# An attention and expert layer on one core: fewer early clears, halved modulation products, the second qkv earlier, the projection weights split later

### What is the reference?

```python
mod = (_silu(L0_c) @ L0_wmod).reshape(4, 6, 1, -1)
sa, ca, ga, sb, cb, gb = (mod[:, i] for i in range(6))
ga = (2 * (ga >= 0) - 1) * jnp.maximum(jnp.abs(ga), 0.25)   # gb likewise
h = _layernorm(x) * (1 + ca) + sa
x = x + ga * attention(h, w_atten, w_proj)      # rope, causal softmax, 16 heads of 16
h = _layernorm(x) * (1 + cb) + sb
x = x + gb * moe(h, gate_w, w1, w2, w3, sw1, sw2, sw3)   # top 2 of 8 experts, and a shared one
```

### Which lines change?

The nine clears that SyncE starts at the front become six, and the other eleven are started by ScalarE at steps 0 to 20. The second half of the later modulation products is made after the second batch's `h_turn`. The second batch's `qkv1` goes from step -11 to -14, its `qk_turn0` from step -12 to -13. The piece `settle` (split of the gate and projection weights, and on SyncE the load of the first expert part) goes from step -13 to -8.

```diff
-FRONT_SECOND = {"stats": -39, "norm": -36, "h_turn": -35, "qkv0": -31, "qk_turn0": -28, "qkv1": -27, "qk_turn1": -26,
+FRONT_SECOND = {"stats": -39, "norm": -36, "h_turn": -35, "qkv0": -31, "qk_turn0": -29, "qkv1": -30, "qk_turn1": -26,
                 "stack0": -25, "stack1": -20}
...
-SETTLE = FRONT_FIRST["stack1"] + 6
+SETTLE = -8
...
-EARLY_CLEAR = 9
+EARLY_CLEAR = 6
...
                         nc.scalar.copy(h_p[0][:, :], hf).then_inc(S["h_hi"], 1)
                         if b == 1:
+                            act.wait_ge(S["mod_done"], 2)
+                            nc.scalar.copy(mod4[:, 2 * C:4 * C], ST[1][0:B, :]).then_inc(S["mod_copied"], 1)
+                        if b == 1:
                             fixed(0, 1, 1)
                             fixed(1, 1, 1)
...
                         if key == ("front", "qk_turn1", 0):
 
-                            for j in range(2):
-                                act.wait_ge(S["mod_done"], j + 1)
-                                nc.scalar.copy(mod4[:, 2 * C * j:2 * C * (j + 1)], ST[j][0:B, :])\
-                                  .then_inc(S["mod_copied"], 1)
+                            act.wait_ge(S["mod_done"], 1)
+                            nc.scalar.copy(mod4[:, 0:2 * C], ST[0][0:B, :]).then_inc(S["mod_copied"], 1)
...
-            def later_modulations():
+            def later_modulations(j):
                 pe.wait_ge(S["ld_wmod_late"], 16)
-                for j in range(2):
-                    for k in range(KC):
-                        last = M(ST[j][0:B, :], csilu[:, k, :], wstage[:, k, 2 * C * j:2 * C * (j + 1)],
-                                 start=(k == 0), stop=(k == KC - 1))
-                    last.then_inc(S["mod_done"], 1)
+                for k in range(KC):
+                    last = M(ST[j][0:B, :], csilu[:, k, :], wstage[:, k, 2 * C * j:2 * C * (j + 1)],
+                             start=(k == 0), stop=(k == KC - 1))
+                last.then_inc(S["mod_done"], 1)
...
+                if key == ("front", "h_turn", 1):
+                    later_modulations(1)
                 if name in ("qkv0", "qkv1"):
...
                     if key == ("front", "qk_turn1", 0):
-                        later_modulations()
+                        later_modulations(0)
```

### What did one profiled run look like?

The page is one execution under the profiler, slowest core; times in us unless marked ns, Lnnn a source line. Parts: engine busy times, 40 slices in busy tenths (PEclk is TensorE's granted clock), DMA queues, the critical chain, the costliest instruction groups (busy, mean ns, idle before and its releaser), DMA issues.

```text
span 282.2 us, 5521 instructions
## 1 busy us (share of the span) xinstructions
PE 224.4 (80%) x1709; PEld 184.8 (65%) x1709; DVE 195.2 (69%) x564; ACT 122.8 (44%) x283; POOL 75.7 (27%) x93
## 2 busy tenths in 40 slices
PE   6988776868978897779779779875499999999600
PEld 3562455747867786558647669774499999999500
DVE  6564866666766789776875777876368777775366
ACT  4335622342652364535456663353054555655200
POOL 6121020011101111041100620345511644544472
PEclk9999997797997999999998988999599999999955
DMA  6999723773397002721613570011252334421093
GB/s 214 341 337 336 205 85 112 227 220 132 131 248 201 2 2 85 206 85 38 193 45 108 140 192 8 0 39 59 76 163 61 93 112 123 130 60 37 6 326 114
DMA packets 29973, 37.33 MB, mean 132 GB/s; under 512 B 4068, under 2 KB 24805, under 8 KB 29946
## 3 DMA queue, kind: packets, MB, share of 16 engines
q1 hardware_dynamic: 24234, 28.89, 35.2%
q0 software_dynamic: 1872, 4.23, 4.3%
q10 hardware_dynamic: 3840, 3.86, 4.1%
HBM read 16.60 MB, written 14.86 MB: 111 GB/s over the span
## 4 chain that ended last, share of the span: by engine, by line
PE 45%; DVE 23%; DMA 10%; issue 7%; SPq 6%; ACT 5%; POOL 4%; POOLq 0%; ACTq 0%; DVEq 0%
PE ST L1124 10%; PE Y L1124 6%; PE A L1124 5%; SPq L441 4%; DVE rowmax L898 3%; PE TB L1124 3%; DMA rows<-in_wqkv 2%; PE SQ L1326 2%; PE SQ L1163 2%; PE Y L1177 2%; PE ST L1144 2%; POOL xs L523 2%; DMA arena_hi<-m_lo 2%; PE ST L1093 2%; DMA rows<-ys 2%
## 5 line engine op out<-in xcount | busy, mean ns | idle before, releaser
L898 DVE TENSOR_REDUCE rowmax<-SQ 128x2 f32<-128x256 f32 (+1 forms) x64 | 34.5, 552 | 15.5 <-PE SQ L1163 15.2
L614 ACT ACTIVATE PR<-ST 128x384 f32<-128x384 f32 x64 | 31.3, 492 | 27.1 <-PE ST L1144 24.3
L1163 PE MATMUL SQ<-arena_lo,arena_hi 126*128 126x256 f32 (+1 forms) x128 | 30.9, 330 | 0.0
L567 POOL DMA_INDIRECT ys<-V,target x23 | 22.4, 973 | 30.0 <-DVE target L1076 26.0
L1144 PE MATMUL ST<-arena_hi,arena_lo 128*128 128x256 f32 (+1 forms) x128 | 28.6, 306 | 0.0
L523 POOL DMA_INDIRECT xs<-rows,slot x16 | 17.0, 1064 | 40.9 <-DVE slot L865 37.3
L699 ACT ACTIVATE ra<-ST 128x176 f32<-128x176 f32 x39 | 12.4, 317 | 30.7 <-PE ST L1124 30.6
L535 POOL TENSOR_TENSOR ra<-ra,rb 128x256 f32<-128x256 f32 x8 | 7.7, 969 | 62.0 <-DVE rb L943 62.0
L1159 PE MATMUL SQ<-mask_b,ident_b 128*128 128x256 bf16 x64 | 19.5, 304 | 6.1 <-DVE rowmax L898 4.0
L1163 PEld LDWEIGHTS SQ<-arena_lo,arena_hi 126*128 126x128 f32 x128 | 22.4, 218 | 0.1
L1093 PE MATMUL ST<-ones_b 128*128 128x256 bf16 x64 | 18.9, 296 | 3.4 <-DMA arena_hi<-m_lo 2.1
(11 more groups left out here) (267 smaller groups left out, 665.5 us busy)
## 6 DMA issues: line engine op xcount, KB each, us to landing
wstage<-in_w SPq DMA_DIRECT2D x14, 352.0 KB
xs<-gb_bc SPq DMA_DIRECT2D x9, 520.0 KB, 9.2
xs<-gb_bc ACTq DMA_DIRECT2D x7, 520.0 KB, 4.4
PR<-xs SPq DMA_DIRECT2D x19, 130.0 KB, 2.1
arena_hi<-qk_hi SPq DMA_DIRECT2D x16, 128.0 KB, 3.0
arena_lo<-qk_hi SPq DMA_DIRECT2D x16, 128.0 KB, 3.1
spread<-mods SPq DMA_DIRECT2D x4, 384.0 KB, 3.9
wstage<-in_wmod SPq DMA_DIRECT2D x1, 1024.0 KB, 7.0
```

The costliest lines, as they stand in the source:

```text
L567: G.indirect_dma_start(out=ys[:, :], out_offset=bass.IndirectOffsetOnAxis(ap=target[:, j % XR:j % XR + 1], axis=0), in_=yrow[:, j % YR, :] ...
L614: nc.scalar.activation(PR[:, n % PSLOTS, :], ST[n % 2][:, 0:3 * P], ACT.Exp, scale=D ** -0.5)\
L898: VE.tensor_reduce(rowmax[:, t, col:col + 2], src, AX.X, ALU.max).then_inc(S["sq_free"], 1)
L1163: last = M(bk[:, e, 0:(t + 1) * P], unit(0, b, c)[0:Q_ROWS, at + t * P:at + (t + 1) * P], unit(1, b, c)[0:Q_ROWS, at:at + (t + 1) * P], st ...
```

### What were the times without the change?

| what | value |
|---|---|
| time, median of 3 runs (lowest to highest) | 283.95 us (281.47 to 284.94) |
| the profiled execution's own time | 284.3 us |
| its span | 282.2 us |
| TensorE busy | 224.4 us (80%) |
| VectorE busy | 195.2 us (69%) |
| ScalarE busy | 122.8 us (44%) |
| GpSimd busy | 75.7 us (27%) |
| mean DMA rate | 132 GB/s |

### Faster or slower?

New time over old: 1.0338, so slower.

| what | before | after |
|---|---|---|
| time, median of 10 runs each (lowest to highest) | 282.24 us (281.47 to 285.31) | 293.22 us (289.40 to 294.92) |
| ratio, 95% interval | | 1.0338 (1.0282 to 1.0395) |
| the profiled execution's own time, its span | 284.3 us, 282.2 us | 295.83 us, 293.7 us |
| TensorE, VectorE, ScalarE busy | 224.4, 195.2, 122.8 us | 228.9, 194.8, 123.1 us |
| mean DMA rate | 132 GB/s | 127 GB/s |

The kernel became 3.4% slower.

A forecast was written before the change was run, and what follows sets the result against it. The front was taken as bound by VectorE's and TensorE's order of work together with one transfer queue. First keys 2.5 to 3 us late, about half absorbed, led to 285.6 us, range 281.8 to 288.4.

The forecast's parts named there:

- the load behind the stack: In the front, first expert part loads behind second batch's stack, ending near 51.5 us; keys come 2.5 to 3 us late.
- three clears fewer stand ahead of the stacks: In the front, a removed cost: three fewer clears stand before the stack transfers; no separate size was given.
- The second qkv ahead of the first scores: In the front, 2.4 us of products delay early maxima; 1.68 us of warming products join the path; turn at 42.4 us.
- about half of this to be absorbed: In the long pipeline after the front, about half of the first keys' 2.5 to 3 us lateness would be absorbed.
- The strongest way to the other side: The removed 2.5 us of wait reaches the end and the first expert part holds up nothing, giving 281.4 us.

### Why was the prediction wrong?

The kernel became slower by 3.4% (ratio 1.0338; medians 282.24 and 293.22 us). Two causes of about equal size make most of it. First, the clears of the buffer `xs` that were taken out of the front and now run beside the third batch's stack, six transfers of q and k that TensorE waits for: with six early clears alone the kernel before took 286.61 us (ratio 1.0164, interval 1.0083 to 1.0245). With nine again the changed kernel took 289.93 us; its ratio, 1.0321, cannot be told from 1.0338, but the wait at that stack fell from 5.59 to 1.14 us. Second, the second batch's second qkv placed ahead of the row maxima: alone it took 286.89 us (1.0140, 1.0082 to 1.0198), and undone alone it left the changed kernel at 289.86 us (ratio 1.0237, with an interval that overlaps the changed kernel's). The later split of the projection weights, with the load of the first expert part behind it, is the third cause and the smallest: alone 284.36 us (1.0062, 1.0023 to 1.0100). The product of the three ratios is 1.037, inside the interval of the whole change, 1.0282 to 1.0395.

I predicted 285.6 us, in a range of 281.8 to 288.4, a rise of 1.65 us over the 283.95 us that three runs of the kernel before had given; half of the 2.5 to 3 us that I put on the front makes 1.25 to 1.5 us, so the figure stands a little above its own sum. Over ten runs each the medians lie 10.98 us apart. Point by point:

- **The direction, and the load behind the stack: right.** I said that the first part would be loaded only after the second batch's six stack transfers and that VectorE's maxima would stand behind its split. The changed kernel shows it: the load is issued at 50.59 us, lands after 3.40 us, at 53.99 us and not near the 51.5 us that I put, and VectorE waits 3.33 us. With the split two steps earlier, ahead of the stack, that wait was 0.27 us and the first exponential came at 55.04 us; it had come at 58.30 us, and at 57.79 us with nine early clears back.
- **"three clears fewer stand ahead of the stacks": the step that failed.** I counted the clears as taken away and put the place where they go at nothing; I also held that only the first 55 us matter, and this half of the loss arises at 83 to 94 us of the changed kernel. ScalarE starts the three added clears, 520 KB each, at steps 14, 16 and 18, over the third batch's stack, which the query score between the 20th and the 21st exponential waits for: the wait grew from 1.94 to 5.59 us. With six early clears alone in the kernel before it was 5.67 us, and the exponentials were level with the old ones up to the 20th and 4.16 us late at the 21st; in the front nothing came earlier (first exponential at 52.28 us, before at 51.92 us). The two streams shared the 16 DMA engines: from 78.2 to 84.8 us the queue that carries the stack took 45.3% of their time and the queue of the clears 51.4%, in the kernel before 90.2% and 11.2%. With eleven clears still on ScalarE but none at steps 14 to 18, the wait was 0.96 us, so it is the place and not ScalarE's time; that kernel took 287.87 us. The Trainium skill says in "Trainium Kernel Development and Optimization", section Key Constraints, that DMAs issued from SyncE, ScalarE and GpSimd run on the same 16 DMA engines and interleave, and that issuing from several engines only saves the sequencer's issue time. The trace agrees, with a landing of 5.31 us in place of 3.85 us for the same stack transfer.
- **The second qkv ahead of the first scores: mechanism right, size too small.** I put the second batch's last turn at 42.4 us against 42.03 us. In the changed kernel it started at 44.31 us, with this order alone at 46.81 us, of which some 1.0 us stood already before this order acts. VectorE's second rotation waits 3.9 us for the turn behind the second qkv, and all maxima stand behind it; TensorE then waits 2.0 us until the first maximum frees its bank. I had counted the seven warming products (products of `ones_b` that TensorE makes between its pieces) at the old 1.68 us, but after that wait they took 2.67 us in the changed kernel. The keys that I put near 54 us began at 57.29 us.
- **"about half of this to be absorbed": wrong.** In single profiles a late front alone is partly taken up by the wait that the kernel before has at the third batch's stack: with the order alone the lateness falls from 4.66 to 3.11 us between the 20th and the 21st exponential, with the later split alone from 1.05 us late to 0.50 us early. The times bear out only a small part of this: with the later split alone the first exponential came 2.28 us late, and the medians still lay 1.91 us apart. In the changed kernel the stack is late by itself, and 5.17 us of lateness grow to 9.19 us there. That the parts cost more together than alone is not shown, as their product, 1.037, is no smaller than the whole, 1.0338.
- **The strongest way to the other side** was that the removed wait of VectorE on the projection weights would reach the end. The wait did go, but the part did not land early enough: with the later split alone VectorE waited 3.51 us for it, and the kernel took 0.6% more.

What stays open: whether the divided modulation products gave something back in the end. With them and the order the kernel took 285.17 us, with the order alone 286.89 us, but the ratios, 1.0172 and 1.0140, point the other way and their intervals (1.0048 to 1.0296, 1.0082 to 1.0198) overlap. In the front they did, as the traces show: counted from the first batch's last turn, the second batch's `h_turn` began after 2.4 us in all six profiles with them and after 4.1 us in all four without, and its qkv after 6.5 and 7.3 us: a gain of 1.7 and 0.8 us, where I had estimated 0.9 us.

### What carries over to other kernels?

A transfer taken out of a busy stretch has to be followed to the place where it now runs: there it can stand beside a transfer that an engine waits for, and that place has to be priced with the same care as the one it left. On engines that work through a fixed list, a piece moved ahead holds up all behind it until its own partner on the other engine is done, so each moved piece is checked against what its engine would have done in the meantime. Slack behind a delay is no reason to write half of the delay off: with the later split alone the first exponential was 2.28 us late, and 1.91 us of it stood in the medians.

### What did the runs show of the hardware that was not expected?

The queue that issues was slowed too, not only the landing: while ScalarE's clears ran, single issues of 128 KB stack transfers from SyncE took 0.99 to 1.49 us with six early clears alone, in the kernel before 0.60 to 0.62 us at the same place. Of the 3.8 us by which the query score behind them came later, 2.3 us had gathered before the last of the six was issued.

Behind a short idle time TensorE can run slower. After a wait of 2.03 to 2.04 us for the maxima, the seven warming products took 2.43 to 3.16 us in five of the six profiles with the second qkv ahead (2.67 us in the changed kernel, 2.43 us with the order alone); in the four profiles without that wait they took 1.68 us. The granted clock from 41.7 to 45.0 us of the changed kernel was 0.58 of full, most of it at 1.2 GHz. In the sixth profile, after the same wait with nine clears put back, they took 1.68 us at full clock (2.4 GHz), so the wait alone doesn't decide it. The table by stretches of the changed kernel (window, its length, busy time and instructions of TensorE, its weight loads, VectorE, ScalarE and GpSimd, granted clock, DMA share, GB/s):

```profile
41.70:45.00 3.30, 3.30 (x11) 1.41 (x11) 0.42 (x1) 0.00 (x0) 0.00 (x0) 0.58 0.00 0
```

and the same stretch of the run with nine early clears back, at a granted clock of 1.00:

```profile
42.40:45.50 3.10, 3.02 (x18) 1.67 (x17) 0.57 (x2) 0.76 (x3) 0.00 (x0) 1.00 0.00 0
```

The Trainium skill, "TensorE: Matmul & The Clock Gate", Part 1, says that "the default state is throttled, and activity releases the throttle"; the five slower profiles agree with it, and the sixth shows that an idle time of this length need not bring the lower clock.
